# Moving the exponentials of a small causal softmax one slot later in ScalarE's program of a software-pipelined two-layer kernel

## What was changed

ScalarE's block for the first softmax's exponentials leaves its place near the end of slot `scores1` (-5 of each sequence) and comes in the next slot (-4), directly behind that slot's `exponentials`. Its waits, its four activations and its semaphore signals are the same; no other engine's program changes.

```diff
                 for slot in range(SLOT0, SLOT1):
                     if 0 <= slot < SLOTS * B:
                         exponentials(slot)
+                    if (b := due(slot - 1, "scores1")) is not None:
+                        act.wait_ge(s["max1_ready"], b + 1)
+                        act.wait_ge(q_in[0], 96 * (b + 1))
+                        for g in range(KG):
+                            for i, at in query_groups[g]:
+                                n = (i + 1) * P
+                                last = af(p1[:, g, at:at + n], bk(5 + g)[:, at:at + n], ACT.Exp, bias=neg_max1[:, i:i + 1],
+                                          accum_out=den1[:, i:i + 1])
+                            last.then_inc(s["p1_ready"], 1)
                     if (quad := quad_due(slot, 6)) is not None:
                         take_quad(quad)
...
                         act.wait_ge(s["v1_psum"], b + 1)
                         af(v1[:].rearrange("p j d -> p (j d)"), bk(7), ACT.Copy).then_inc(s["v1_ready"], 1)
-                    if (b := due(slot, "scores1")) is not None:
-                        act.wait_ge(s["max1_ready"], b + 1)
-                        act.wait_ge(q_in[0], 96 * (b + 1))
-                        for g in range(KG):
-                            for i, at in query_groups[g]:
-                                n = (i + 1) * P
-                                last = af(p1[:, g, at:at + n], bk(5 + g)[:, at:at + n], ACT.Exp, bias=neg_max1[:, i:i + 1],
-                                          accum_out=den1[:, i:i + 1])
-                            last.then_inc(s["p1_ready"], 1)
                     if (b := due(slot, "turn1")) is not None:
```

## The program it belongs to

```python
def _L1_attn_ref(x, WQ, WK, WV):
    q = x @ WQ
    k = x @ WK
    v = x @ WV
    scores = jnp.einsum('bsd,btd->bst', q, k) / jnp.sqrt(jnp.asarray(dk, x.dtype))
    scores = jnp.where(causal[None, :, :], scores, jnp.asarray(-jnp.inf, x.dtype))
    attention = jax.nn.softmax(scores, axis=-1)
    return jnp.einsum('bst,btd->bsd', attention, v)
...
xn = _layernorm(x, axis=-1)
s = _L1_attn_ref(xn, L1_attn_WQ, L1_attn_WK, L1_attn_WV)
g = _silu(_L1_ffn_ref(xn, ...))      # 16 heads, top-2 of 8 experts and a shared one
x = x + s * g
```

## Baseline

| what | before |
|---|---|
| time, median of 3 runs | 1234.25 us (1234.1 to 1243.52) |
| span of the profiled execution, first to last instruction | 1232.8 us |
| TensorE (PE) busy | 1074.8 us, 87% of the span |
| VectorE (DVE) busy | 957.7 us, 78% |
| ScalarE (ACT) busy | 622.7 us, 51% |
| mean granted TensorE clock | 0.930 of full speed |
| share of the chain that ended last: PE, DVE, ACT | 32%, 21%, 5% |

### Its profile

One profiled execution on the slowest core, in us unless ns is written; L12 is line 12 of the kernel. 1 busy time (PEld: TensorE's weight loads), 2 busy tenths in 40 slices (PEclk: granted clock), 3 DMA queues, 4 the chain that ended last, 5 costly groups with the idle time before them and its releaser, 6 DMA issues.

```text
span 1232.8 us, 19175 instructions
## 1 busy us (share of the span) xinstructions
PE 1074.8 (87%) x6753; PEld 683.2 (55%) x6753; DVE 957.7 (78%) x1490; ACT 622.7 (51%) x1111; POOL 308.9 (25%) x371
## 2 busy tenths in 40 slices
PE   6669999999777897899889988998998989999897
PEld 6457887888533443454554454454455446446454
DVE  6857987979368896789789899888979987665524
ACT  2647758575242543436535653645643553363632
POOL 2065554553211400320311042032014130100000
PEclk9669999999888798979989998998998999999999
DMA  7658777767246243325335433533543441230010
GB/s 191 198 190 267 227 217 220 230 219 221 72 98 148 91 114 77 119 73 132 99 96 112 127 102 97 122 110 98 119 120 96 113 107 36 36 70 29 15 49 18
DMA packets 96621, 150.24 MB, mean 122 GB/s; under 512 B 26536, under 2 KB 55536, under 8 KB 96464
## 3 DMA queue, kind: packets, MB, share of 16 engines
q1 hardware_dynamic: 73392, 72.33, 23.3%
q0 software_dynamic: 22976, 76.43, 20.9%
q10 hardware_dynamic: 160, 0.26, 0.1%
HBM read 124.33 MB, written 11.54 MB: 110 GB/s over the span
## 4 chain that ended last, share of the span: by engine, by line
PE 32%; DVE 21%; issue 8%; ACT 5%; DMA 3%; POOL 3%; SPq 1%; DVEq 0%; ACTq 0%; POOLq 0%
PE bank L1246 8%; DVE neg_max L1769 4%; PE bank L1335 3%; DVE sc_state L298 3%; PE bank L1275 3%; ACT probs L1570 2%; PE bank L1340 2%; PE bank L1252 2%; PE bank L1294 2%; POOL expert_out L1723 2%; PE bank L1326 2%; DVE sc_y L315 2%; DMA q_all<-turned_rows 1%; PE bank L1330 1%; DVE sc_ub L308 1%
## 5 line engine op out<-in xcount | busy, mean ns | idle before, releaser
L1570 ACT ACTIVATE probs<-bank 128x1024 f32<-128x1024 f32 (+1 forms) x192 | 169.0, 880 | 253.6 <-PE bank L1252 188.4
L1769 DVE TENSOR_REDUCE neg_max<-bank 128x2 f32<-128x1024 f32 (+3 forms) x256 | 203.0, 814 | 109.7 <-PE bank L1252 73.2
L1246 PE MATMUL bank<-q_all,kk 49*128 49x512 f32 (+3 forms) x1024 | 204.4, 499 | 44.8 <-ACT probs L1570 26.1
L212 POOL DMA_DIRECT2D sc_bc_wide<-scan_bc x128 | 73.0, 572 | 416.2 <-DVE sc_ub L291 220.0
L1246 PEld LDWEIGHTS bank<-q_all,kk 49*128 49x128 f32 x1024 | 87.1, 195 | 144.7 <-ACT probs L1570 57.8
L779 PE MATMUL bank<-xcol,wst 128*128 128x256 f32 x624 | 150.1, 384 | 0.6 <-ACT xcol L841 0.6
L298 DVE TENSOR_TENSOR_SCAN sc_state<-sc_a,sc_ub 128x1024 f32<-128x1024 f32 x64 | 146.0, 2281 | 0.0
L1294 PE MATMUL bank<-kr,q_all 48*128 48x512 f32 (+3 forms) x512 | 113.6, 479 | 25.0 <-DVE neg_max L1769 23.6
L900 POOL DMA_INDIRECT xrow<-sorted_in,token_of x78 | 103.3, 1324 | 118.0 <-PE bank L766 63.2
L779 PEld LDWEIGHTS bank<-xcol,wst 128*128 128x128 f32 x624 | 114.5, 194 | 13.5 <-issue 0.9
L925 DVE SCALAR_TENSOR_TENSOR hid<-bank,wst,gel 128x256 f32<-128x256 f32 x156 | 67.5, 475 | 37.0 <-issue 23.7
(11 more groups left out here) (312 smaller groups left out, 1777.6 us busy)
## 6 DMA issues: line engine op xcount, KB each, us to landing
sc_bc_wide<-scan_bc POOLq DMA_DIRECT2D x128, 512.0 KB, 5.0
wst<-in_wexp SPq DMA_DIRECT2D x39, 512.0 KB, 4.1
rec_wide<-head_recips SPq DMA_DIRECT2D x31, 256.0 KB
p_t<-gates_turned SPq DMA_DIRECT2D x14, 512.0 KB, 6.1
q_all<-p_t SPq DMA_DIRECT2D x48, 128.0 KB, 4.8
q_all<-q_kind SPq DMA_DIRECT2D x46, 128.0 KB, 4.3
sorted_out<-xrow SPq DMA_DIRECT2D x7, 640.0 KB
rows_all<-in_x SPq DMA_DIRECT2D x8, 256.0 KB, 4.4
```

Source lines behind the costliest of these rows:

```text
L1246: mm(bank[1][:, par, at:at + n], kk[rows, b % 2, kt * P:(kt + 1) * P], q_all[rows, quad // 2 % 3, pair, kt * P:L].bitcast(F32), start=(at ...
L1570: af(probs[:, slot % RING, :, 0:width], bank[1][:, :, 0:width], ACT.Exp, scale=0.125).then_inc(s["p_ready"], 1)
L1769: last = v.tensor_reduce(neg_max[:, quad % 2, pr:4:2, i], bank[0][:, :, at:at + (i + 1) * P], AX, ALU.max, negate=True)
```

## Timing with the edit

Run time stayed within half a per cent, down by 0.38%.

The changed kernel takes 1230.1 us (median of 20 runs, 1224.5 to 1235.69) against 1234.17 us (20 runs, 1228.6 to 1243.52). The ratio is 0.9962, with a 95% interval of 0.9945 to 0.9979: 4.7 us less (2.6 to 6.8). The profiled execution took 1231.08 us, its span is 1229.3 us, its mean granted clock 0.933.

What follows compares the result with a forecast made beforehand. The prediction held that no engine alone sets the pace: TensorE waits for ScalarE's exponentials, VectorE for TensorE's maxima. Seven places at 1.1 us make 8 us, so 1234.25 - 8 = 1226 us, between 1218 and 1235.

Steps and rivals of the forecast that it cites:

- the attention's exponentials would come 2.8 us earlier: On ScalarE, in the place shown: the next slot's attention exponentials start at about 698.1 us instead of 700.93.
- the first softmax's block would begin at most 0.2 us later: On ScalarE: the attention's exponentials fit almost wholly into the old wait of about 4 us, delaying the block at most 0.2.
- not all of it would reach the end: Of up to 2.7 us, half the places give about 1.4 us and half about 0.7, as VectorE's other work does not move.
- seven places at 1.1 us: Whole kernel: seven sequences count, the first place lying before the attention's first slot; 7 x 1.1 = 8 us gained.
- TensorE's next scores start up to 2.7 us sooner: On TensorE, in the place shown: the next scores, at 702.02 us before, can start up to 2.7 us sooner.
- the way to a slower kernel: Banks 5 to 7 freed later, projections stop TensorE before the scores, clock falls: five places at 1 + 0.8 us, 1243 us.
- VectorE is next in line: Behind TensorE, VectorE limits the gain: it had idled for TensorE only 1.43 us in one place, 0.18 us in another.

## Review

### Why the prediction was near, and where its sum was wrong

The forecast was 1226 us (1218 to 1235); the kernel went from 1234.17 to 1230.1 us, 4.7 us less by the ratio (2.6 to 6.8) where 8 were forecast. The direction and the mechanism were right; the gain was forecast 1.7 times as large as it was.

In this part, a place is the stretch around one sequence's first softmax, and what it gives is read in one profile of each kernel: by how much the start of the attention's exponentials, four slots behind the slot of the first softmax's scores, comes nearer to their start in that slot.

**The main cause.** ScalarE no longer holds the attention's exponentials of one slot behind the first softmax's, once a sequence. They start 2.8 us sooner there in six of the sequences, so TensorE's next scores stop waiting for them: TensorE's waits for these exponentials fell from 20.3 to 14.2 us in sum. That this is the cause, and not ScalarE's own saved idle time, was seen by giving ScalarE 1.1 us of useless work behind the block: three places kept their gains (1.41, 0.93 and 4.04 us against 1.41, 1.12 and 4.05), and the kernel still took 0.9975 (0.9953 to 0.9996) of the time before. With the change made in sequence 6 alone, that place gave 4.05 us as in the full change, and the kernel took 0.9972 (0.9949 to 0.9996), 3.5 us less; no other place was tried by itself.

ScalarE had the scores of that slot ready and could not take them up, because its program goes in order. The Trainium skill says so in TensorE: Matmul & The Clock Gate, section Architectural detail: the array is 16× 32×32, not 1× 128×128: ScalarE and VectorE are strictly first in, first out. The trace agrees: 4.12 us of idle time in front of the first softmax's block, with the attention's scores complete for the last 0.8 us of it.

**What was right.** That the attention's exponentials would come 2.8 us earlier: measured 2.8 us in sequences 1 to 6, 0.97 in sequence 7. That the first softmax's block would begin at most 0.2 us later: 0.1 in sequences 1 to 6, but 2.0 in sequence 7. That not all of it would reach the end.

**What was wrong: seven places at 1.1 us.** The prediction multiplied a mean of 1.1 us by seven sequences. It had let TensorE's next scores start up to 2.7 us sooner; they started 2.8 us sooner in sequence 6 alone, 1.1 in 2 and 4, 1.0 in 7, 0.2 in 3, and 0.1 later in 1 and 5. So the places give from 4.05 us gained to 0.12 lost, by what else stands in TensorE's queue:

- Sequences 1 and 5 give nothing (0.1 us lost). The recurrence's output projection stands in front of the next scores and claims bank 7, which the last of the four moved exponentials frees; it ends when it ended before. With the projections moved to banks 5 and 6, which come free earlier, both places gave 1.24 us. The prediction had this wait only as the way to a slower kernel. It did not make it slower; it took the gain of two places.
- Sequences 2, 3 and 4 also have a projection there, which waits for an earlier of the four exponentials. They give 0.81, 1.41 and 1.12 us; of the 1.12 in sequence 4, 0.75 go one slot later, where TensorE waits for a transfer.
- Sequence 6 has none: TensorE had stood idle for 2.74 us, and its matmuls then ran at half clock (eight score matmuls 2.08 us instead of 1.14). It gives 4.05 us.
- Sequence 7, the last, has none either, but there the maxima came sooner: the exponentials had been held up by 0.97 us only, and the first softmax's block, which ran while ScalarE had no scores yet, now begins 2.0 us later, with the next exponentials right behind it. It gives 0.42 us.

**"VectorE is next in line"** was shown for sequence 6 only: with 1.1 us less work on VectorE in the changed kernel, that place gave 1.06 us more, and sequences 2, 4 and 7 stayed within 0.1 us. In sequence 2 it is ScalarE that runs without a pause, and in sequence 4 the scores still stand behind a projection.

**The sum.** The places add up to 7.6 us in the two profiles, near the 8 forecast, but by luck, since about half of it is TensorE's clock, and between the places 4.3 us are lost again. In sequence 3, two kernels with the old order there had no dip of the clock and so gave 1.18 and 1.19 us of the 1.41. In sequence 6, with the old order and useless matmuls on TensorE through the wait, the clock stayed up and the place gave 2.62 of the 4.05 us. What the order itself gives, read four slots on, is then 0.81 + 0.23 + 1.12 + 1.43 + 0.42, less 0.12 and 0.11, which is 3.8 us, or 3.0 with what is left in sequence 4 one slot later; the timed runs show 4.7 (2.6 to 6.8), which fits both. The clock's share did not show in the time: with useless matmuls in both waits of the kernel before, both dips were gone from the profile, yet the kernel took 1.0017 (0.9994 to 1.0041) of its time and its mean granted clock was no higher (0.932 against 0.933). The dip of sequence 6 is in both profiles that have the old order and the whole wait there, that of sequence 3 in one of three. Whether they are there in most executions, or return elsewhere when they are kept away, stays open: each kernel has one profile.

### What to carry to other kernels

When an in-order engine waits for a late input, look for what stands behind that wait in its program and is already ready; moving the block behind it costs the block little where its own input comes well behind that work's (0.1 us in six places here, but 2.0 us in the one where its input came first). But count the gain place by place, by what stands next in the queue of the engine that is set free: a buffer freed by the moved block keeps its claimant where it was, and exchanging buffers can set the claimant free (1.24 us at each of two places here, though the time of the whole kernel did not show it). Do not add up what one pair of profiles shows at half clock; price a place at the same clock on both sides.

### What the runs showed of the hardware that was not expected

Where the clock dips fall changes from profile to profile. At sequence 3, behind the same waits of TensorE (1.46 us, a projection, then 0.26 us), eight score matmuls took 1.97 us in one kernel and 1.14 us in another that had the same program at that place. TensorE: Matmul & The Clock Gate of the Trainium skill, in Part 1: The HAM clock gate, What's actually happening, says of a kernel's start that the same kernel shows different numbers of slow matmuls from run to run; the two rows show the like in the middle of a kernel.

Its section HAM oscillation — how this bites in real kernels tells of a kernel whose clock fell to half behind every wait between two groups of matmuls. At sequence 6 the trace agrees (2.74 us without a matmul, then 0.50 granted, in both profiles that have this wait); waits of 1.82 us at sequences 1 and 5 of the kernel before were followed by the full clock (1.00 granted). And a gap that was filled paid in its place, 1.14 us instead of 2.08 for the eight matmuls, but not in the time of the whole kernel.
